# A graph layer on one core: row-tiled key features, a segment sum in two streams of 64-node blocks, GpSimd loops written out

## The diff under test

1. Stage A transposes only the twice normalised rows; the projection for the graph part uses that transpose too and divides the result by a per-row factor. The scale `g1` goes into the weights and `be1` into the biases, by small products in the setup. One Newton root serves both norms.
2. The key features are made for two tiles at a time, in products over 64 partitions whose two heads lie in different halves of the rows of the array and write to different banks.
3. The exponentials and `v` stay in fp32 and the key-value product is a single fp32 product.
4. The segment sum has blocks of 64 nodes (128 blocks) and two streams, one from each end of the sorted edges; the two tiles of a super go to different halves of the PSUM partitions. One-hots are 64 wide. Stores of blocks wait for the store before, not for themselves; the accumulator ring has 8 places (4 before), the gather ring 4 (5 before).
5. Ranks take 4 columns of edges a step (8 before), 16 steps a chunk (8 before), and are read out by one maximum in place of a product and a sum. The setup counts 128 blocks, its running sum is one scan instruction.
6. GpSimd's scatters and gathers are written out, without loops, copies to staging tiles and waits for each chunk's DMAs.

```diff
-BLOCKS = N // P
+LANES = 64
+BLOCKS = N // LANES
-SORT_COLS = 8
+SORT_COLS = 4
-GS = 5
-AR = 4
+GS = 4
+AR = 8
...
 # setup, VectorE and TensorE: one comparison and two products per block
-            with dve.Fori(1, BLOCKS // OHB) as r:
-                for b in range(OHB):
-                    if b % 2 == 0:
-                        hold(dve, counted, r * OHB + (b + 2 - OHB))
-                    one_block(OHB * r + b, b)
+            one_blocks(1, HIST_SPLIT)
+            dve.wait_ge(loaded_w, 16 * LOADS_W)
+            vec.tensor_scalar(g1w[:, :], g1c[:, :], WS, None, ALU.mult)
+            vec.tensor_copy(be1_2[:, :, :], be1c[:, :].unsqueeze(2).broadcast_to([P, KB, 2])).then_inc(g1_made, 1)
+            one_blocks(HIST_SPLIT, BLOCKS // OHB)
...
-            k, d = 0, 1
-            while d < HALF:
-                vec.tensor_copy(runs[:, 1 - k, 0:d], runs[:, k, 0:d])
-                link(vec.tensor_tensor(runs[:, 1 - k, d:HALF], runs[:, k, d:HALF], runs[:, k, 0:HALF - d], ALU.add))
-                k, d = 1 - k, 2 * d
+            link(vec.tensor_tensor_scan(runs, counts, zeros, 0.0, ALU.add, ALU.add))
...
 # GpSimd: scatter and gather
-            with pool.Fori(0, CHUNKS) as i:
-                hold(pool, addr_made, i + 1)
-                g.tensor_copy(stage_rec[:, :, :], rec[:, bass.ds(i * CCOLS, CCOLS), :]).then_inc(staged, 1)
-                g.tensor_copy(stage_addr[:, :], addr[:, bass.ds(i * CCOLS, CCOLS)]).then_inc(staged, 1)
-                hold(pool, staged, 2 * i + 2)
-                for c in range(CCOLS):
-                    pool.indirect_dma_start(
-                        out=slots_d, out_offset=bass.IndirectOffsetOnAxis(ap=stage_addr[:, c:c + 1], axis=0),
-                        in_=stage_rec[:, c, :], in_offset=None).then_inc(scattered, 16)
-                hold(pool, scattered, (i + 1) * (16 * CCOLS))
+            for c in range(COLS):
+                if c % CCOLS == 0:
+                    hold(pool, addr_made, c // CCOLS + 1)
+                pool.indirect_dma_start(
+                    out=slots_d, out_offset=bass.IndirectOffsetOnAxis(ap=addr[:, c:c + 1], axis=0),
+                    in_=rec[:, c, :], in_offset=None).then_inc(scattered, 16)
             pool.wait_ge(phase_done, 4)
             pool.wait_ge(slots_loaded, 16)
-            def gather(i, count):
-                g.tensor_copy(stage_dst[:, 0:count * SUP],
-                              slots[:, bass.ds(i * (SEG * SUP), count * SUP), 2].bitcast(I32)).then_inc(dst_staged, 1)
-                hold(pool, dst_staged, i + 1)
-                for gr in range(count * SUP // GT):
-                    hold(pool, seg_full, i * SEG + (GSUP * gr + GSUP))
...
+            for gr in range(TILES // GT):
+                hold(pool, seg_full, GSUP * gr + GSUP)
+                for t in range(GT):
+                    pool.indirect_dma_start(
+                        out=ring[:, gr % GS, t, :], out_offset=None, in_=h_d,
+                        in_offset=bass.IndirectOffsetOnAxis(ap=slots[:, gr * GT + t, 2:3].bitcast(I32), axis=0))\
+                        .then_inc(gathered[gr % GS], 16)
...
 # stage A, VectorE: ranks
             def rank(i, r):
                 hold(dve, rank_full, i * SORT_STEPS + (r + 1))
-                settle()
-                vec.tensor_tensor(picked, ps[:, RANK_BANK, :].rearrange("p (c b) -> p c b", b=BLOCKS),
-                                  onehot[:, r % 2, :, :], ALU.mult).then_inc(rank_free, 1)
-                hold(dve, rank_free, i * SORT_STEPS + (r + 2))
-                ch.step(vec.tensor_reduce(pos[:, r * SORT_COLS:(r + 1) * SORT_COLS], picked, X, ALU.add))
+                vec.tensor_reduce(pos[:, r * SORT_COLS:(r + 1) * SORT_COLS],
+                                  ps[:, RANK_BANK, :].rearrange("p (b c) -> p c b", c=SORT_COLS), X, ALU.max)\
+                    .then_inc(rank_free, 1)
...
 # stage A, VectorE: low halves that go away
-                    vec.scalar_tensor_tensor(v[:, 1, t, :, 0:DH],
-                                             mm_bank(MM_A["v", t]).rearrange("p (h e) -> p h e", e=DH), 1.0 / WS,
-                                             v[:, 0, t, :, 0:DH], ALU.mult, ALU.subtract).then_inc(lo_made, 1)
...
-                def e_low(m):
-                    hold(dve, hi_made, high(("e", m)))
-                    vec.scalar_tensor_tensor(kp[:, m // NT % 2, 1, m % NT, :], tmp[:, tm["e", m] % MMB, :], FS,
-                                             kp[:, m // NT % 2, 0, m % NT, :], ALU.mult, ALU.subtract)\
-                        .then_inc(lo_made, 1)
...
 # stage A, TensorE: key features and the key-value product
+            def features(banks, lhs):
+                for tt in range(2):
+                    for c, (p, q) in enumerate(PARTS):
+                        for e in range(2):
+                            rows = slice(e * DH, (e + 1) * DH)
+                            ins = mm(banks[e][:, tt * NF:(tt + 1) * NF], lhs(tt, rows, p),
+                                     pbd[rows, q, e * NF:(e + 1) * NF], start=c == 0, stop=c == len(PARTS) - 1)
+                            if tt and c == len(PARTS) - 1:
+                                ins.then_inc(mm_full, 1)
...
-                for r in range(4):
-                    e = r // 2
-                    ins = mm3(ps[:, KV_BANK, r * VW:(r + 1) * VW],
-                              [([kp[:, h % 2, p, t, r * P:(r + 1) * P] for p in range(2)],
-                                [v[:, p, t, 2 * h + e, :] for p in range(2)]) for t in range(NT)])
+                for r in range(4):
+                    e, at = r // 2, r % 2 * P
+                    for t in range(NT):
+                        f = t % 2 * NF + at
+                        ins = mm(ps[:, KV_BANK, r * VW:(r + 1) * VW], kp[:, h % 2, t // 2 * 2 + e, f:f + P],
+                                 v[:, t, 2 * h + e, :], start=t == 0, stop=t == NT - 1)
...
-                    for t in range(NT):
-                        bank = a_bank(("e", NT * h + t), i, last)
-                        mm3(bank, [(both(kT, h, slice(t * P, (t + 1) * P)), both(pbd, al))]).then_inc(mm_full, 1)
...
+                    for t in range(0, NT, 2):
+                        features(e_banks(i, NT * h + t), lambda tt, rows, p: kT[rows, p, h, (t + tt) * P:(t + tt + 1) * P])
...
 # stage B, TensorE and VectorE: a super
-                mm3(ps[:, SEG0 + k % 2, :],
-                    [([oh[:, k % 2 * SUP + t, p, :] for p in range(2)],
-                      [ring[:, gr % GS, k % GSUP * SUP + t, p * D:(p + 1) * D] for p in range(2)])
-                     for t in range(SUP)]).then_inc(seg_full, 1)
+                for c, (p, q) in enumerate(PARTS):
+                    for u in range(SUP):
+                        ins = mm(ps[u * LANES:(u + 1) * LANES, SEG0 + k % 2, :], oh[:, k % 2 * SUP + u, p, :],
+                                 ring[:, gr % GS, k % GSUP * SUP + u, q * D:(q + 1) * D],
+                                 start=c == 0, stop=c == len(PARTS) - 1)
+                ins.then_inc(seg_full, 1)
...
-                        oh[:, b * SUP + t, :, :], lane_ids[:, :].unsqueeze(1).broadcast_to([P, 2, P]),
-                        slots[:, bass.ds(c, 1), 0], w.unsqueeze(2).broadcast_to([P, 2, P]), ALU.is_equal, ALU.mult)
+                        oh[:, b * SUP + t, :, :], lane_ids[:, :].unsqueeze(1).broadcast_to([P, 2, LANES]),
+                        slots[:, bass.ds(c, 1), 0], w.unsqueeze(2).broadcast_to([P, 2, LANES]), ALU.is_equal, ALU.mult)
...
 # stage B, SyncE: stores of finished blocks
-                        with sp.If(here < nxt):
-                            sp.dma_start(agg_d[bass.ds(here * P, P), :], acc[:, a, :]).then_inc(agg_stored, 16)
-                            hold(sp, agg_stored, (here + 1) * 16)
+                        for u, flagged in ((0, up), (1, down)):
+                            with sp.If(flagged > BLOCKS - 1):
+                                hold(sp, agg_stored[u], flagged * 16)
+                                store_block(u, flagged, a)
+                            with sp.If(flagged < BLOCKS):
+                                hold(sp, agg_stored[u], flagged * 16 + AGG_CREDIT)
```

More of the change, by code:

```diff
@@ L84, in some @@
     return [(name, k) for k in range(n)]
[L90 to L110, removed]
+MM_A = order_of(some("q") + some("k") + some("v")
+                + [u for h in range(PAIRS) for u in [("e", 4 * h + t) for t in range(NT)] + [("g", h)]])
+HL_B0 = 0
 B_STEPS = MS + 5
@@ L139 @@
 MM_D0 = MM_BB + CHUNKS * len(MM_B)
-TR_B0 = CHUNKS * TR_A
-for o in (MM_A, MM_B, MM_B1, A_BODY[3], A_LAST[3]):
+TR_B0 = 0
+for o in (MM_A, MM_B, MM_B1):
     assert not len(o) % MMB
@@ new lines, in _ @@
+            vec.tensor_copy(hl[:, 1, :], first_i).then_inc(first_split, 1)
+            dve.wait_ge(pe_setup, 2)
+            half = SUPERS // 2
+            for u in range(SUP):
+                for h in range(2):
```

(39 more changed lines are left out.)

770 lines of the change are left out of this document (358 added, 412 removed).

## The program it belongs to

```python
xn = layernorm(x)
# 1. graph part: project, weight each edge's row, sum by target node (src is the target, dst the source of a row)
h = xn @ Wg.T
gnn = segment_sum(edge_weight[:, None] * h[dst], src, 8192)
# 2. mixer: 8 heads of 64, 256 random features
z = layernorm(xn) * g1 + be1
q, k, v = split(z @ Wqkv + bqkv)
q_prime, k_prime = (exp(t @ Pmat - rowmax) / sqrt(256) for t in (q, k))     # per head
kv = k_prime.T @ v                      # 256 x 64 per head, over all rows
zn = 1 / (q_prime @ (k_prime.sum(rows) + 1e-6))
x1 = xn + ((q_prime @ kv) * zn) @ Wproj + bproj
mix = x1 + gelu((layernorm(x1) * g2 + be2) @ W1 + b1) @ W2 + b2
x2 = x + gnn + mix
# 3. triangular feed-forward along the features
out = x2 + tril(F2)(gelu(tril(F1)(layernorm(x2)) + fb1)) + fb2
```

## The kernel as it stood

| | |
|---|---|
| median of 3 timed runs | 4245.97 us (4244.28 to 4248.63) |
| profiled execution, its own time | 4247.38 us |
| its span | 4245.6 us |
| busy share of the span | TensorE (PE) 87%, VectorE (DVE) 70%, ScalarE (ACT) 39%, GpSimd (POOL) 54% |
| 400 to 1200 us (stage A) | of 800 us: PE 667.7, DVE 592.0, ACT 421.1, POOL 583.9; granted clock 0.94 and 0.93 |
| 2000 to 3000 us (stage B) | of 1000 us: PE 927.1, DVE 707.5, ACT 273.8, POOL 544.3; granted clock 0.99; DMA engines busy 0.57 |
| 3900 to 4245 us (mostly stage C) | of 345 us: PE 325.1, DVE 235.3, ACT 230.0 |

### Profiler output for the unedited kernel

One profiled execution on the slowest core, in us unless ns is written; L12 is line 12 of the kernel. 1 busy time (PEld: TensorE's weight loads), 2 busy tenths in 40 slices (PEclk: granted clock), 3 DMA queues, 4 the chain that ended last, 5 costly groups with the idle time before them and its releaser, 6 DMA issues.

```text
span 4245.6 us, 84242 instructions
## 1 busy us (share of the span) xinstructions
PE 3680.8 (87%) x21102; PEld 1925.7 (45%) x21102; DVE 2977.9 (70%) x6632; ACT 1655.1 (39%) x3050; POOL 2285.8 (54%) x2268
## 2 busy tenths in 40 slices
PE   3588888888888875999999998999999999999999
PEld 1244344443444442544544554554454455455455
DVE  6677777777777662766766776776776776676676
ACT  2354555554555542222222322322323322222686
POOL 3057777777777776555555555555555555553000
PEclk8799999999999997999999999999999999999999
DMA  3111111111111113655555655555555555563454
GB/s 127 62 42 51 61 47 45 51 51 51 51 41 51 41 42 103 181 168 171 184 157 171 187 166 178 164 168 177 174 172 173 173 181 168 170 180 97 169 191 149
DMA packets 224985, 529.31 MB, mean 125 GB/s; under 512 B 58980, under 2 KB 59108, under 8 KB 220136
## 3 DMA queue, kind: packets, MB, share of 16 engines
q0 software_dynamic: 124928, 303.70, 25.6%
q1 hardware_dynamic: 91240, 204.52, 13.3%
q10 hardware_dynamic: 8448, 16.78, 1.2%
HBM read 420.57 MB, written 104.27 MB: 124 GB/s over the span
## 4 chain that ended last, share of the span: by engine, by line
PE 39%; POOL 24%; issue 18%; DVE 11%; DVEq 2%; DMA 2%; ACT 2%; SPq 1%; POOLq 0%; ACTq 0%
PE ps L1494 30%; POOL slots_d L650 24%; DVE arena L1226 3%; PE ps L1740 3%; PE ps L1799 2%; DVEq L1226 1%; DMA slots_d<-stage_rec,stage_addr 1%; DVE arena L1237 1%; PE ps L1727 1%; DVE arena L1351 1%; ACT arena L712 1%; PE ps L1779 1%; DVEq L340 1%; SPq L510 1%; PE ps L1507 1%
## 5 line engine op out<-in xcount | busy, mean ns | idle before, releaser
L665 POOL DMA_INDIRECT arena<-h_d,stage_dst x1152 | 1202.4, 1044 | 954.8 <-PE ps L1494 687.5
L1494 PE MATMUL ps<-arena 128*128 128x512 f16 (+1 forms) x8832 | 1510.9, 324 | 75.0 <-DMA arena<-h_d,stage_dst 39.5
L650 POOL DMA_INDIRECT slots_d<-stage_rec,stage_addr x1024 | 1027.1, 1003 | 345.6 <-issue 332.6
L1494 PEld LDWEIGHTS ps<-arena 128*128 128x128 f16 x8832 | 673.5, 102 | 775.3 <-issue 122.5
L1237 DVE SCALAR_TENSOR_TENSOR arena<-arena,keep,ps 128x512 f32<-128x512 f32 x576 | 427.5, 742 | 274.1 <-PE ps L1494 182.5
L808 ACT ACTIVATE arena<-ps,nmax 128x256 f32<-128x256 f32 x512 | 214.5, 470 | 887.3 <-DVE nmax L1335 887.3
L1226 DVE SCALAR_TENSOR_TENSOR arena<-lane_ids,slots 128x256 f16<-128x256 f32 x1156 | 506.7, 479 | 0.2 <-DVE slots L1401 0.2
L1494 PE MATMUL ps<-pbd,arena 128*128 128x512 f16 x1536 | 403.2, 388 | 49.8 <-DVE arena L1166 38.6
L1494 PE MATMUL ps<-arena,w_s 128*128 128x512 f16 x1536 | 344.2, 382 | 21.8 <-DVE arena L1389 21.8
L1494 PE MATMUL ps<-w_s,arena 128*128 128x512 f16 x1536 | 341.5, 379 | 2.2 <-DVE arena L1389 2.2
L1740 PE MATMUL ps<-kv,arena 128*128 128x65 f32 x2048 | 269.0, 275 | 68.2 <-DVE arena L1328 67.2
(11 more groups left out here) (211 smaller groups left out, 4494.2 us busy)
## 6 DMA issues: line engine op xcount, KB each, us to landing
arena<-h_d,stage_dst POOLq DMA_INDIRECT x1152
arena<-qT_d SPq DMA_DIRECT2D x17, 1024.0 KB
arena<-xn_d SPq DMA_DIRECT2D x17, 1024.0 KB, 7.5
arena<-in_x SPq DMA_DIRECT2D x16, 1024.0 KB
xn_d<-arena SPq DMA_DIRECT2D x16, 1024.0 KB
qT_d<-arena SPq DMA_DIRECT2D x16, 1024.0 KB, 4.0
h_d<-arena SPq DMA_DIRECT2D x16, 1024.0 KB, 4.3
slots_d<-stage_rec,stage_addr POOLq DMA_INDIRECT x1024
```

The source lines that it names most:

```text
L650: pool.indirect_dma_start(out=slots_d, out_offset=bass.IndirectOffsetOnAxis(ap=stage_addr[:, c:c + 1], axis=0), in_=stage_rec[:, c, :], in ...
L665: pool.indirect_dma_start(out=ring[:, gr % GS, t, :], out_offset=None, in_=h_d, in_offset=bass.IndirectOffsetOnAxis(ap=stage_dst[:, c:c + ...
L1494: ins = mm(bank, lhs[p], rhs[q], start=start and c == 0, stop=c == n - 1)
```

## Forecast, written ahead of the run

The prediction took VectorE's block counting to bound the setup, GpSimd's scatters stage A and TensorE stage B. From 4246 us it took 50 for the earlier boundary and 240 for stage B: 3956, near 3950 us, range 3830 to 4090.

## Measured

The kernel now needs 0.69% more time.

The changed kernel takes 4276.67 us (median of 4 runs, 4271.59 to 4280.80), beside 4247.3 us for the kernel before: ratio 1.0069, 95% interval 1.0057 to 1.0082. It is slower by 0.7%, where 3950 us was forecast.

What follows compares the result with a forecast made beforehand.

Steps and rivals of the forecast that it cites:

- What the row-tiled features, the fewer transposes and VectorE's dropped low halves free in stage A is hidden behind: Stage A: TensorE's and VectorE's savings don't show, since GpSimd's scatters, 243.2 to 1660.8 us, set its end.
- 88 us less were forecast: Stage A: written-out scatters take 83 us per 64 against 88.6, so about 1330 us in all.
- GpSimd's pace of 1.306 us per scatter: Stage A: each written-out scatter was forecast to cost 1.00 us busy and 0.33 us issue.
- the 30 us that were to come back: Setup: scan and shorter first chunk return perhaps 30 us of the about 70 us for twice as many blocks.
- near 280 us: End of setup: scatters start near 280 us and end near 1610 us, the boundary about 50 us earlier.
- 0.85 forecast: Stage B: with column halves side by side, a super takes three product times and a drain, about 0.85 us against 1.47.
- two thirds of TensorE's saving: Stage B: of at most 355 us over 576 supers, 240 us count; accumulator handoffs and the attention's chain become visible.
- The strongest way to the other side: Stage B: halves don't overlap, shape changes drain the array, some 0.1 us lost per super; about 4270 us; slower had 0.07.

## Looking back

### Why the prediction was wrong

The kernel with the change took 4276.67 us, 0.7% more than the 4247.3 us of the kernel before, where 3950 us was forecast. The sign was wrong. Of the 327 us between forecast and result, 178 lie in stage A (from the first to the last scatter), 117 in stage B (from the first to the last gather), 16 in the setup and 10 in what follows these stretches; 6 are the rounding of 3956 to 3950.

**The main cause is the fp32 key-value product in stage A.** With v and the exponentials in fp16 and the same product issued as three fp16 products, the kernel took 4086.64 us: 190 us less than the changed kernel, 3.7% less than the kernel before. That edit touches no other product, and ScalarE's and VectorE's work per chunk stayed; it leaves out the low halves that full accuracy needs. One product of a pair of heads takes 3.79 us in fp32 and 1.64 us as three fp16 products, 8.6 us more per chunk. While it was there TensorE's granted clock was 0.89 in stage A, 0.96 without it, and the other large products took 0.257 us in place of 0.238 us, 3.6 us more per chunk.

**The step that failed first: "What the row-tiled features, the fewer transposes and VectorE's dropped low halves free in stage A is hidden behind" GpSimd's scatters.** The forecast took it that TensorE's part of a chunk only shrinks. The fp32 product and the added rank products stand in it as nothing, without a reason. The rows showed both paces close together: a chunk of scatters took 88.6 us, and the addresses for them, the last result of a chunk on TensorE and VectorE, came every 85.8 us. The change took 4.7 us of features off TensorE per chunk, but added 9.7 us of busy time for the fp32 product and 6.7 us of rank products (16 steps of four columns in place of 8 of eight, since there are twice as many blocks). The addresses of the changed kernel come every 94.9 us, 9.1 us later per chunk, and GpSimd waits for them. The stretch of the scatters grew by 90 us where 88 us less were forecast (1417.6 to 1330). In the run with fp16 products the addresses came every 81.9 us and the stretch was 1337.3 us: GpSimd's pace of 1.306 us per scatter was forecast well, and holds only where TensorE is quicker.

**The rank products were not priced.** Issued twice in the kernel before, they cost 35 us (4279.01 against 4244.1 us), and 4.2 us per chunk of TensorE's 6.6. Part of that was hidden there behind GpSimd; in the changed kernel, where nothing hides it, it wasn't tried.

**The setup was priced too low by 16 us.** Twice the comparisons cost 54.4 us in place of 70, but of the 30 us that were to come back not 2 us did: the first scatter starts at 296.1 us, not near 280 us, against 243.2 us before.

**Stage B gained half of the forecast: 123 us, not 240.** The product time was right: the halves do run side by side, 0.87 us against 1.47 us per super, the step that sums 256 edges (0.85 forecast). The step that failed is taking two thirds of TensorE's saving, 240 of 355 us, as time. With all six products back at full width and the rest of the change kept, the gathers' stretch grew by only 52 of the 123 us. The other 71 us come from other parts. Of those VectorE's narrower one-hots are a large one: made 128 wide again, 64 us were lost (each figure is for one part undone alone, so they overlap and don't add up). With the gather ring back at 5 places and the accumulator ring at 4, 69 us were lost, and VectorE's waits for the stores of finished blocks rose from 29.0 to 131.3 us; that shows what twice as many blocks need, not a gain over the kernel before. The supers are handed between VectorE and TensorE one by one. With three full-width products per super, half of the work and without the pauses at a change of the array's shape, stage B gained just 24 us more, and the waits for one-hots rose from 44.0 to 79.3 us. So the pauses did not decide stage B; that VectorE's side of the exchange was nearly as long as TensorE's products is read from these runs and wasn't measured by itself. The granted clock may have taken part as well: from 2000 to 3700 us it was 0.97 with the change, 0.99 before, 1.00 with six products of full width and 0.96 with three; its share was not separated.

The strongest way to the other side that was named, halves that don't overlap (near 4270 us), gives nearly the measured time by a cause that isn't there; that is luck. And the fp16 run's 4086.64 us lies in the forecast's range of 3830 to 4090 us by 3 us: even without the product that was left out of the sum the forecast would have been 137 us off, most of it in stage B.

In sum: setup +53, stage A +90, stage B -123, the start of the gathers and the end +10, together +30 us in the profiled runs.

What stays open: why the granted clock of stage A is lower with the fp32 product. The clock is granted at two levels, and stretches of the changed kernel run at the lower one. In two timeline parts of it, 12 us apart, twelve equal products take 2.76 us and then 4.83 us:

```profile
824.65 0.83 PE L1496 MATMUL ps<-pbd,arena 64*128 64x256 f16 x12 [2.42 <-DVE arena L1077]
...
826.07 2.76 PE L1426 MATMUL ps<-arena 128*128 128x512 f16 x12
...
836.98 1.46 PE L1496 MATMUL ps<-pbd,arena 64*128 64x256 f16 x12 [2.24 <-DVE arena L1077]
...
839.45 4.83 PE L1426 MATMUL ps<-arena 128*128 128x512 f16 x12
```

Ahead of the slow ones TensorE had waited 2.24 us for VectorE, but ahead of the fast ones 2.42 us. The fp16 run has the same wait at this place (6.8 us per chunk, 7.0 in the changed kernel) and more idle time of TensorE in all (153.7 against 102.6 us of 944), and its clock is 0.96. So these waits by themselves don't explain the 0.89. What a product split in three with its low halves would gain stays open too: in the kernel before the exponentials' low halves took VectorE 16 x 0.686 = 11 us per chunk. What part of stage B's gain the written-out gathers have wasn't tried either.

### What to carry to other kernels

When two engines pace a stage within a few per cent of each other, sum what a change adds on both, not only what it removes; the bound moves to the engine that was second. A single fp32 product is no saving over three fp16 products because it is one: price it from an fp32 product of the same shape in the trace (here 16 took 3.79 us, 48 in fp16 1.64 us), and set against that what the low halves cost the other engines. A finer blocking halves the product that it is made for, and doubles counts, rank steps and stores elsewhere; put each in the sum. For an exchange between two engines, price the whole round and not one engine's busy time. A total of waits can hold one long wait from before the stage (133.4 of 309.1 us here); read it by window.

### What the runs showed of the hardware that was not expected

- A 65-column fp32 product with 128x128 weights takes 3.79 / 16 = 0.237 us, an fp16 one 1.64 / 48 = 0.034 us: 7 times, and 2.3 times the three fp16 products that replace it. The Trainium skill, "FP8 and Floating Point Precision", TensorE Precision Notes, gives true fp32 four passes through the array. By that page an estimate for fp32 is 4/3 of three fp16 products; this trace shows 2.3 times. Weight loads are part of it: the fp32 loads of the changed kernel are two instructions of 216 ns on the mean per product, busy for 269.5 us beside the products' 278.6 us, and the fp16 loads one of 97 ns in the fp16 run. Whether the loads or the products set the pace was not separated.
- Two 64-column halves of the array, issued in turn, ran six 512-column products in about the time of three of full width (0.87 against 0.84 us a super; twelve in a row took 1.49 us), with 0.41 us without a weight load after each super.
- The granted clock differed with the kind of TensorE work: 0.89 in stage A with the fp32 product and 0.96 without, and in stage B 0.97 with six half-width products per super, 0.96 with three of full width and 1.00 with six. No run shows why.
- A mean can mislead: VectorE's comparisons of 1024 columns in the setup took 671 ns on the mean with the change and 909 ns before, but 484 and 485 ns at the median. A few long ones make the difference (four took 17.17 us in the kernel before); what held them wasn't looked for.
